# Signs instead of bound vectors: the scaled parts of x made by GpSimd from the finished parts

## What was changed

VectorE no longer makes `xd_part`. Its setup now makes `dsign`, the product of both signs per column, and `dscale`, the product of both means with the sigmoid's factor per head. GpSimd, once it has made the low part of a half of `xt_part`, multiplies high and low part of each 256 columns together by the sign into `xd_part`; `xt_d` is now raised by GpSimd, and its wait on it before the low part of the second half is gone. The tanh takes `dscale` of its head as its scale. The call sites of `xt_split_d` are removed from VectorE's list.

```diff
@@ tanh (ScalarE)
+                else:
+                    act.wait_ge(signs_ready, 2)
                 activation(prob[:, 0:2, :].rearrange("p a t -> p (a t)"), src[:, 0:T], ACT.Tanh,
-                           scale=2.0 * HD ** -0.5)
+                           scale=dscale[:, h:h + 1])
@@ xt_split_lo (GpSimd)
                 for half in halves:
                     pool.wait_ge(xt_hi, i * 8 + 2 * h + half + 1)
-                    if half == 1:
-                        pool.wait_ge(xt_d, i * 8 + 2 * h + 2)
                     tt(xt_part[:, half, LO, :, :].rearrange("p a t -> p (a t)"),
...
                     pool.sem_inc(raw_used, 1)
+                if isinstance(i, int) and i == 0 and h == 0:
+                    pool.wait_ge(signs_ready, 2)
+                    pool.sem_inc(xd_begun, 1)
+                for half in halves:
+                    pool.wait_ge(xt_lo, i * 8 + 2 * h + half + 1)
+                    pool.sem_inc(xd_begun, 1)
+                    for dt in range(2):
+                        col = h * DT_ + half * 2 + dt
+                        last = nc.gpsimd.tensor_scalar(xd_part[:, half, :, dt, :],
+                                                       xt_part[:, half, :, dt, :].bitcast(F32),
+                                                       dsign[:, col:col + 1], None, ALU.mult)
+                    last.then_inc(xt_d, 1)
@@ alpha_and_dcol, now alpha_and_signs (VectorE, once)
+                link(v.tensor_tensor(dscale[:], alpha[:, 0, :], alpha[:, 1, :], ALU.mult))
+                v.tensor_scalar(dscale[:], dscale[:], 2.0 * HD ** -0.5, None, ALU.mult).then_inc(signs_ready, 1)
...
-                for k in range(2):
-                    t4 = cols_tmp[:, k, :].rearrange("p (h k) -> p h k", h=H)
-                    link(v.tensor_tensor(t4, t4, alpha[:, k, :].unsqueeze(2).to_broadcast([P, H, DT_]), ALU.mult))
-                link(v.tensor_tensor(tmp, tmp, w, ALU.subtract))
-                link(v.tensor_tensor(w, tmp, w, ALU.add))
-                link(v.tensor_tensor(dcol[:], cols[:, 0, :], cols[:, 1, :], ALU.mult))
+                v.tensor_tensor(dsign[:], tmp[:, 0, :], tmp[:, 1, :], ALU.mult).then_inc(signs_ready, 1)
@@ xt_split_d (VectorE), removed with its six call sites
-                    for dt in range(2):
-                        v.tensor_scalar(xd_part[:, half, HI, dt, :], src, dcol[:, col:col + 1], None,
-                                        ALU.mult).then_inc(xt_dhi, 1)
-                    for dt in range(2):
-                        last = v.scalar_tensor_tensor(xd_part[:, half, LO, dt, :], src, dcol[:, col:col + 1],
-                                                      xd_part[:, half, HI, dt, :].bitcast(F32), ALU.mult,
-                                                      ALU.subtract)
-                    last.then_inc(xt_d, 1)
```

More of the change, by code:

```diff
@@ L121, in build @@
         vb = sb("vb", [P, D])
-        dcol = sb("dcol", [P, NT_])
+        dsign = sb("dsign", [P, NT_])
+        dscale = sb("dscale", [P, H])
         bo8 = sb("bo8", [P, T])
@@ L203, in build @@
         setup_dve = sem("setup_dve")
+        signs_ready = sem("signs_ready")
+        xd_begun = sem("xd_begun")
         wk_ready, vb_ready, weights_ready = sem("wk_ready"), sem("vb_ready"), sem("weights_ready")
@@ L212, in build @@
         prob_step, prob_ready = sem("prob_step"), sem("prob_ready")
-        xt_dhi = sem("xt_dhi")
         c_hi, c_lo = sem("c_hi"), sem("c_lo")
@@ L647, in tanh @@
                     act.wait_ge(prob_ready, i * H + h)
+                else:
+                    act.wait_ge(signs_ready, 2)
                 src = bank("qk", h)
                 activation(prob[:, 0:2, :].rearrange("p a t -> p (a t)"), src[:, 0:T], ACT.Tanh,
-                           scale=2.0 * HD ** -0.5)
+                           scale=dscale[:, h:h + 1])
                 activation(prob[:, 2, :], src[:, T + P:2 * T], ACT.Tanh,
-                           scale=2.0 * HD ** -0.5).then_inc(bank_free[bank_of("qk", h)], 1)
+                           scale=dscale[:, h:h + 1]).then_inc(bank_free[bank_of("qk", h)], 1)
             def c_split_hi(i, c):
@@ L1085, in split, with alpha_and_signs @@
                 link(v.tensor_tensor(dst[:, :, LO, :], s3, dst[:, :, HI, :].bitcast(F32), ALU.subtract))
-            def alpha_and_dcol():
+            def alpha_and_signs():
                 dve.wait_ge(abs_summed, 1)
@@ L1130, in late_split @@
                 dve.sem_inc(weights_ready, 1)
[L1132 to L1142, removed]
-                    for dt in range(2):
-                        src = raw_slot("xt", h)[:, half * 512 + dt * T:half * 512 + (dt + 1) * T]
-                        col = h * DT_ + half * 2 + dt
-                        v.tensor_scalar(xd_part[:, half, HI, dt, :], src, dcol[:, col:col + 1], None,
-                                        ALU.mult).then_inc(xt_dhi, 1)
-                    for dt in range(2):
-                        src = raw_slot("xt", h)[:, half * 512 + dt * T:half * 512 + (dt + 1) * T]
-                        col = h * DT_ + half * 2 + dt
-                        dve.wait_ge(xt_dhi, i * 16 + (2 * h + half) * 2 + dt + 1)
-                        last = v.scalar_tensor_tensor(xd_part[:, half, LO, dt, :], src, dcol[:, col:col + 1],
-                                                      xd_part[:, half, HI, dt, :].bitcast(F32), ALU.mult,
-                                                      ALU.subtract)
-                    last.then_inc(xt_d, 1)
             def probs(i, h):
@@ L1343, in linear @@
             def linear(i, nxt):
-                ahead = {4: lambda: xt_split_d(nxt, 0, [0]), 5: lambda: xt_split_d(nxt, 0, [1])}
                 for s in range(3, NT_ + 9):
@@ L1383, in linear @@
                     if q == NT_ // 2 - 1 and a == 0 and nxt is not None:
-                        xt_split_d(nxt, 1)
                         probs(nxt, 0)
@@ L1393, in linear @@
                                                ALU.add).then_inc(bank_free[bank_of("yt", q)], 1)
-                    if nxt is not None and s in ahead:
-                        ahead[s]()
                 ln_prepare(i, 1)
@@ L1434, in heads @@
                 probs(i, 1)
-                xt_split_d(i, 2)
                 key_min(i, 1, 0)
@@ L1462, in heads @@
                 et_lo_parts(i, 1, 3)
-                xt_split_d(i, 3)
                 if ffn:
@@ L1525, in first @@
             def first():
-                alpha_and_dcol()
-                xt_split_d(0, 0)
+                alpha_and_signs()
                 wk_split()
                 v_bind()
-                xt_split_d(0, 1)
                 probs(0, 0)
```

## The program it belongs to

```python
def _ste_sign(w):
    alpha = jnp.mean(jnp.abs(w), axis=-1, keepdims=True)   # one per head
    hard = alpha * jnp.sign(w)
    hard = jnp.where(hard == 0, alpha, hard)
    return jax.lax.stop_gradient(hard - w) + w             # in value: hard
q_bind, k_bind, v_bind = _ste_sign(bv_q), _ste_sign(bv_k), _ste_sign(bv_v)
xh = x.reshape(B, T, H, HD)                                # H = 4, HD = 512
Q, K, V = xh * q_bind, xh * k_bind, xh * v_bind
scores = jnp.einsum('bthd,bshd->bhts', Q, K) * HD ** -0.5
attn = jnp.where(causal, jax.nn.sigmoid(scores * 4.0), 0.0)
out = jnp.einsum('bhts,bshd->bthd', attn, V)
```

## Where the time went without the edit

| | |
|---|---|
| time, median of 3 runs | 2838.09 us (2831.87 to 2845.87) |
| span of the profiled execution | 2830.5 us |
| busy: TensorE / VectorE / ScalarE / GpSimd | 88% / 84% / 56% / 51% |
| TensorE's granted clock, mean | 0.962 |
| chain of waits, by engine | PE 30%, DVE 23%, issue 20%, POOL 17%, ACT 8% |

### Profiler output for the unedited kernel

The page is one execution under the profiler, slowest core; times in us unless marked ns, Lnnn a source line. Parts: engine busy times, 40 slices in busy tenths (PEclk is TensorE's granted clock), DMA queues, the critical chain, the costliest instruction groups (busy, mean ns, idle before and its releaser), DMA issues.

```text
span 2830.5 us, 53621 instructions
## 1 busy us (share of the span) xinstructions
PE 2480.9 (88%) x16002; PEld 2200.2 (78%) x16002; DVE 2368.7 (84%) x4828; ACT 1598.4 (56%) x5058; POOL 1435.1 (51%) x1120
## 2 busy tenths in 40 slices
PE   3898989989898998989989898998988989889895
PEld 3787778788787887778877787887878877878785
DVE  6779888898888978889798888878889788887975
ACT  2384663747557475563746647475574745638463
POOL 5264453645546364464645536355464644636441
PEclk8899999999999999999999999999999999999997
DMA  5011121112212021121211212022120211211100
GB/s 188 17 57 49 53 97 46 68 38 76 75 46 82 29 84 61 53 83 49 70 47 53 97 46 76 30 76 75 46 87 34 76 60 53 90 46 62 52 31 30
DMA packets 51348, 175.99 MB, mean 62 GB/s; under 512 B 5024, under 2 KB 5152, under 8 KB 46752
## 3 DMA queue, kind: packets, MB, share of 16 engines
q1 hardware_dynamic: 51104, 172.70, 17.4%
HBM read 139.13 MB, written 33.55 MB: 61 GB/s over the span
## 4 chain that ended last, share of the span: by engine, by line
PE 30%; DVE 23%; issue 20%; POOL 17%; ACT 8%; DMA 1%; POOLq 1%; DVEq 0%; ACTq 0%; SPq 0%
PE bank L344 7%; PE bank L346 7%; PE bank L345 7%; POOL e_buf L998 5%; POOL c_part L956 4%; DVE xa L1246 2%; POOL yr L1019 2%; PE bank L488 2%; DVE t_part L1196 2%; DVE xd_part L1146 2%; PE bank L446 2%; DVE xd_part L1152 2%; PE bank L397 2%; POOL xn_part L982 2%; ACT e_buf L682 2%
## 5 line engine op out<-in xcount | busy, mean ns | idle before, releaser
L760 ACT ACTIVATE e_buf<-bank,qmin 128x64 f32<-128x64 f32 x1024 | 311.7, 333 | 165.5 <-DVE e_buf L1323 165.5
L344 PE MATMUL bank<-ct_part,t_part 128*128 128x256 f32 x1024 | 316.3, 309 | 84.9 <-DVE t_part L1196 84.9
L344 PE MATMUL bank<-m_part,t_part 128*128 128x256 f32 x1024 | 313.3, 306 | 48.8 <-DVE t_part L1370 48.1
L998 POOL TENSOR_TENSOR e_buf<-e_buf,qrden 128x512 f32<-128x512 f32 x256 | 269.7, 1057 | 103.7 <-DVE qrden L1338 97.7
L346 PE MATMUL bank<-ct_part,t_part 128*128 128x256 f32 x1024 | 297.7, 291 | 0.0
L345 PE MATMUL bank<-ct_part,t_part 128*128 128x256 f32 x1024 | 297.0, 290 | 0.0
L346 PE MATMUL bank<-m_part,t_part 128*128 128x256 f32 x1024 | 289.0, 282 | 0.0
L345 PE MATMUL bank<-m_part,t_part 128*128 128x256 f32 x1024 | 288.7, 282 | 0.0
L693 ACT ACTIVATE t_part<-bank 128x512 fp32r<-128x512 f32 x256 | 149.9, 599 | 238.6 <-PE bank L346 224.7
L344 PEld LDWEIGHTS bank<-ct_part,t_part 128*128 128x128 f32 x1024 | 202.6, 198 | 95.3 <-DVE t_part L1196 72.5
L943 POOL TENSOR_TENSOR xt_part<-raw,xt_part 128x512 fp32r<-128x512 f32 x128 | 169.3, 1327 | 190.7 <-DVE xd_part L1152 129.6
(11 more groups left out here) (165 smaller groups left out, 8594.4 us busy)
## 6 DMA issues: line engine op xcount, KB each, us to landing
raw<-in_xt SPq DMA_DIRECT2D x64, 512.0 KB, 3.5
raw<-in_ctx SPq DMA_DIRECT2D x64, 512.0 KB, 4.6
xa<-in_x SPq DMA_DIRECT2D x64, 512.0 KB, 3.7
raw<-in_ctxt SPq DMA_DIRECT2D x64, 512.0 KB, 3.3
out<-x SPq DMA_DIRECT2D x32, 1024.0 KB, 3.8
vb<-in_bv_v SPq DMA_DIRECT2D x1, 1024.0 KB, 7.9
x<-in_bt SPq DMA_DIRECT2D x1, 1024.0 KB, 8.7
x<-in_art SPq DMA_DIRECT2D x1, 544.0 KB, 7.8
```

Source lines behind the costliest of these rows:

```text
L344: mm(dst, stat(HI), mov(HI), start=first, stop=False)
L760: one = activation(e_buf[:, o + h * LD:o + (h + 1) * LD], bank("q", s)[:, h * LD:(h + 1) * LD], ACT.Exp, bias=qmin[:, s % 2, h:h + 1], sca ...
L998: tt(v, v, qrden[:, n % 2, :].unsqueeze(2).to_broadcast([P, LH, LD]), ALU.mult).then_inc(q_norm, 1)
```

## Expected

It took TensorE, 88% busy, and its waits for VectorE as the bound; 3, 1 to 2 and 1 us gave 5.5 us a round, about 88 over 16, with GpSimd's load mostly in idle time: 2750 us, range 2700 to 2805.

## Timing with the edit

The kernel now needs 2.2% more time.

The kernel after takes 2903.6 us, the median of 4 runs (2900.43 to 2909.13), beside 2837.01 us for the kernel before, the median of 4 runs: a ratio of 1.0217, with a 95% interval of 1.0179 to 1.0254. It is slower by 2.2%, some 67 us. The profiled execution has a span of 2907.4 us and a mean granted clock of 0.953 (before 2830.5 us and 0.962).

What follows compares the result with a forecast made beforehand.

Steps and rivals of the forecast that it cites:

- the price of a multiply: GpSimd, four multiplies of 512 columns per head: 0.53 us each by estimate from 2128 ns for 2048 columns, 136 us in all.
- the sign of the forecast: Whole kernel: faster by over 0.5% given 0.90, within 0.5% given 0.05, slower by over 0.5% given 0.05.
- Most of this fits into idle time: GpSimd: 51% busy and losing a 129.6 us wait for VectorE, it absorbs most of the 136 us of added multiplies.
- The path to the other side: Early linear stage: multiplies over 1 us ahead of the normalising instruction delay it and slow VectorE, about 2870 us; slower given 0.05.
- The gain: Whole round: removing VectorE's scaled-part instructions and less idling at low clock save 5.5 us a round, about 88 us over 16.
- about 3 us a round at the end: End of round: eight VectorE instructions ahead of the second layernorm's last sums and statistics go, saving about 3 of 5.8 us.
- Another 1 to 2 us: Heads and early linear stage: four instructions ahead of a wanted tile and eight delaying VectorE, 1 to 2 us a round together.
- four more instructions in the heads: Heads, 1282 to 1286 us: four VectorE instructions stand ahead of a wanted tile; part of the 1 to 2 us.
- The microsecond a round for a higher granted clock: Around the low-clock stretch after 1250 us, granted clock 0.83: less TensorE idling gives about 1 us more a round.

## Review

### Why the prediction was wrong

**The main cause.** The change made the kernel slower because GpSimd's tensor-scalar with a single operation takes 1603 ns for 512 columns, and two pairs of them, 6.2 us, stand in each round in front of the normalising instructions that TensorE's transposes wait for early in the linear stage. The changed kernel took 2903.6 us, the kernel before 2837.01. With nothing changed but a second operation, a multiply by 1.0, the instruction took 711 ns and the kernel 2776.73 us, 127 us less than the changed kernel and 1.9% less than the kernel before it. With the slow form kept and only these four multiplies moved to later steps, it took 2832.21 us, level with the kernel before. Why the form with less arithmetic is the slower one stays open.

**The step that failed is the price of a multiply.** The prediction took GpSimd's own tensor-scalar, 2128 ns for 2048 columns, and divided by four: 0.53 us each, 136 us in all. Measured were 1603 ns and 406.3 us in all. Two things were wrong in the division. The row it was drawn from is a multiply and an add, and the new instruction a multiply alone; the latter is the slower one, at 1.6 us where the same data with two operations took 0.70 to 0.77 us. And there is a part that does not shrink with the columns, about 0.3 us by estimate from 774 ns for 512 columns and 2134 for 2048, so that even the right form costs 0.7 us. Of the 1.07 us by which the price was off, the form is some 0.9. The guess that one operation costs at most what two cost was silent, and it carried the sign of the forecast. The Trainium skill, in the page "GPSIMD Engine Reference", section 4.1 on engine selection, calls one-input instructions on GpSimd "roughly line-rate". The two-operation form, at 0.9 ns a column, fits this, and the one-operation form, at 2.5 to 2.7 ns a column, does not; the measurement decides.

**"Most of this fits into idle time" judged the load by the engine's share of busy time.** GpSimd was 51% busy over the whole and lost a wait of 129.6 us, but for multiplies of 1.6 us the stretch early in the linear stage had no such room. In the round looked at the changed kernel's GpSimd is 9.47 us busy in ten there, and TensorE's granted clock is 0.66 in the ten behind, after a wait of 2.87 us. In all TensorE waited 50.9 us for the normalised tile. This stage grew from 47.8 to 53.3 us a round, in part by the waiting and in part by the lower clock behind it. The heads, the stage of the four attention heads, grew by 1.7 us, with 3.0 us of waits for the scaled parts in each round. With multiplies of 711 ns neither stage was longer than before, so near the length that the prediction had in mind this step held.

**The path to the other side was the right one, and was given 5%.** The prediction named it: multiplies over a microsecond each, ahead of the normalising instruction, for about 2870 us. They took 1.6 us and the time was 2903.6 us. Its second half, that they slow VectorE, hardly came about: of VectorE's instructions that ran beside the multiplies alone only the layernorm's tensor-scalar on 128x512 was over 10% longer than with GpSimd idle, 656 against 542 ns, 45 times, and all of them together some 5 us. Nothing in the profile of the kernel before had a one-operation tensor-scalar on GpSimd to say otherwise, and a price drawn from another form deserved a larger chance of being off.

**The gain was right in mechanism and near in size.** The prediction expected about 3 us a round at the end from taking eight VectorE instructions away. The end, from the last root of the norms in the linear stage to the second layernorm's, went from 11.9 to 9.4 us. The probabilities, which now run while GpSimd takes low parts with two-input instructions, took some of it: in the round looked at, its last two steps took 1.34 and 1.53 us where they had taken 0.36 and 0.56 us. Another 1 to 2 us were expected from the heads and the early linear stage together; with the two-operation form the heads gave 1.1 us and the linear stage nothing. The prediction counted four more instructions in the heads, at 1282 to 1286 us; the trace of the kernel before has eight there, in four pairs, of which the last is

```profile
1284.93 0.87 DVE L1152 SCALAR_TENSOR_TENSOR xd_part<-raw,dcol,xd_part 128x256 fp32r<-128x256 f32 x2
```

The microsecond a round for a higher granted clock is in part there: in the ten microseconds that begin 1.1 us before the second layernorm's root, the granted clock is 0.74 in the mean of 14 rounds before and 0.83 with the two-operation form (over the whole kernel 0.962 and 0.965). What this gives lies within the 1.1 us of the heads. In sum this is 3.4 us a round where 5.5 were forecast, 54 us in place of 88.

### What to carry to other kernels

Price an instruction from a row of the same form, the number of its operations included, and of a like size; where no such row exists, time the form first, since it can cost twice what a seemingly heavier one does. Before giving work to an engine with a low share of busy time, look at what stands behind it in that engine's list: 6.2 us in front of an instruction that TensorE needs cost more than all the relief gave. If a moved instruction must be long, put it where its engine idles and its reader is late; moved from steps 4 and 5 of the linear stage to 12 and 17, the same instructions cost that stage 0.6 us a round in place of 5.5.

### What the runs showed of the hardware that was not expected

- GpSimd's tensor-scalar on 128x512: one operation 1608 and 1617 ns with a column as the factor and 1748 ns with a number; a multiply and an add of a column 767 and 774 ns; two multiplies, the second by a number, 696 ns in one half head and 711 ns over the whole kernel; a tensor-tensor multiply with a broadcast column 1042 ns. Contiguous or in two stretches, fp32r or float32 output made no difference beyond 10 ns. Why the form with less arithmetic is slower, no run here shows.
- VectorE's steps on the probabilities took longer beside GpSimd's two-input tensor-tensor instructions, 1.34 against 0.36 us for a copy of 128x384. The kernel before has such copies too, one of 1.32 us. Over the kernel the three steps on the probabilities took 31.7 us more after the change (169.0 in place of 137.3 us), and VectorE's busy time fell by 252.6 us where 286.0 us of work were removed. Work that is moved ahead in time can land beside another engine's work and be slower there.
